# Threshold search of a mixture-of-experts router: one number per partition as its state, and GpSimd shifts the keys for ScalarE's two candidates

**Trace summary.** One profiled execution on the slowest core, in us unless ns is written; L12 is line 12 of the kernel. 1 busy time (PEld: TensorE's weight loads), 2 busy tenths in 40 slices (PEclk: granted clock), 3 DMA queues, 4 the chain that ended last, 5 costly groups with the idle time before them and its releaser, 6 DMA issues.

```text
span 1703.3 us, 35233 instructions
## 1 busy us (share of the span) xinstructions
PE 1564.6 (92%) x12686; PEld 1087.4 (64%) x12686; DVE 1102.6 (65%) x2358; ACT 843.4 (50%) x1372; POOL 746.1 (44%) x629
## 2 busy tenths in 40 slices
PE   4659999999999999995898856999999999999997
PEld 4535758485857676673787744584857576666756
DVE  7888584857576757427898887646565555546451
ACT  5645444444444444437775764444444444444452
POOL 7513524343434434136786742343434444352503
PEclk9999999999999999998899856999999999999999
DMA  8764716263534435127896652452534334352502
GB/s 264 248 204 122 146 44 130 62 130 55 121 68 104 77 95 84 16 25 169 168 224 152 197 170 43 127 112 71 116 64 103 72 96 78 89 100 67 90 4 32
DMA packets 278134, 184.71 MB, mean 108 GB/s; under 512 B 176552, under 2 KB 264752, under 8 KB 278064
## 3 DMA queue, kind: packets, MB, share of 16 engines
q1 hardware_dynamic: 247344, 141.15, 31.4%
q0 software_dynamic: 30720, 42.62, 16.3%
HBM read 91.43 MB, written 55.06 MB: 86 GB/s over the span
## 4 chain that ended last, share of the span: by engine, by line
PE 81%; DVE 10%; ACT 3%; issue 3%; POOL 2%; DMA 1%; SPq 0%; DVEq 0%; POOLq 0%; ACTq 0%
PE bank L1831 49%; PE bank L1843 25%; PE bank L1778 1%; PE bank L1810 1%; ACT xt L833 1%; DVE bank L356 1%; PE bank L1921 1%; PE bank L1719 1%; DVE bank L1570 1%; DVE xn L1157 1%; DVE xn L1308 1%; PE bank L1892 1%; PE bank L1904 1%; DVE hot_a L1405 1%; POOL w_d L580 0%
## 5 line engine op out<-in xcount | busy, mean ns | idle before, releaser
L1427 DVE SCALAR_TENSOR_TENSOR unit_buf<-bank,sc_cur,xn 128x512 f32<-128x512 f32 (+1 forms) x384 | 253.7, 661 | 371.8 <-PE bank L1831 349.8
L1831 PE MATMUL bank<-xT,rows 128*128 128x512 f16 (+1 forms) x2304 | 477.7, 343 | 1.4 <-ACT xT L940 0.8
L1831 PE MATMUL bank<-xT,w_u 128*128 128x512 f16 (+1 forms) x2304 | 478.0, 344 | 0.0
L884 ACT ACTIVATE xn<-bank,sc_cur 128x512 f32<-128x512 f32 (+1 forms) x384 | 236.2, 615 | 399.9 <-PE bank L1831 384.1
L1843 PE MATMUL bank<-w_d,xs 128*128 128x256 f16 x3840 | 423.4, 273 | 0.0
L1843 PEld LDWEIGHTS bank<-w_d,xs 128*128 128x128 f16 x3840 | 375.2, 98 | 46.5
L1831 PEld LDWEIGHTS bank<-xT,w_u 128*128 128x128 f16 x2304 | 225.4, 98 | 190.0
L1831 PEld LDWEIGHTS bank<-xT,rows 128*128 128x128 f16 x2304 | 216.3, 97 | 162.9 <-DVE w_u L1122 1.2
L508 POOL DMA_INDIRECT gat<-rows_d,id_next x160 | 169.0, 1056 | 261.7 <-issue 200.4
L1433 DVE TENSOR_TENSOR xs<-unit_buf,xs 128x512 f16<-128x512 f32 (+1 forms) x384 | 227.8, 593 | 1.6
L890 ACT ACTIVATE xs<-unit_buf 128x512 f16<-128x512 f32 (+1 forms) x384 | 211.6, 551 | 30.2 <-DVE unit_buf L1427 30.2
(11 more groups left out here) (242 smaller groups left out, 1562.8 us busy)
## 6 DMA issues: line engine op xcount, KB each, us to landing
rows_d<-rows SPq DMA_DIRECT2D x32, 512.0 KB, 4.3
raw_gu<-in_L_ffn_wg SPq DMA_DIRECT2D x16, 1024.0 KB, 6.5
raw_gu<-in_L_ffn_wu SPq DMA_DIRECT2D x16, 1024.0 KB, 9.0
raw_d<-in_L_ffn_wd SPq DMA_DIRECT2D x16, 1024.0 KB, 5.7
x_d<-xs SPq DMA_DIRECT2D x1, 8192.0 KB, 33.2
out_x<-xs SPq DMA_DIRECT2D x16, 512.0 KB, 3.9
xs<-in_L_attn_x SPq DMA_DIRECT2D x7, 1024.0 KB, 7.4
xs<-x_d SPq DMA_DIRECT2D x13, 512.0 KB, 4.8
```

Source lines behind the costliest of these rows:

```text
L884: act.activation(act_s[:, u % 2, 0:w], bank[u % 2][:, 0:w], ACT.Silu, scale=sc_cur[:, 3:4]).then_inc(S.s_ready, 1)
L1427: dve.scalar_tensor_tensor(h32[:, u % HB, 0:w], bank[2 + u % 2][:, 0:w], sc_cur[:, 4:5], act_s[:, u % 2, 0:w], mult, mult).then_inc(S.h32_ ...
L1831: mm = pe.matmul(bank[2 * m + u % 2][:, 0:wide(u)], wgu[m][:, w, k, f * P:(f + 1) * P], xT[:, a * KD + k, SPAN[c]], start=(j == 0 and k == ...
```

**Starting point.**

- median of three runs: 1704.03 us (1703.05 to 1704.36)
- the profiled execution, its time: 1705.04 us
- its span in the trace: 1703.3 us
- TensorE (PE) busy: 1564.6 us, 92%
- VectorE (DVE) busy: 1102.6 us, 65%
- ScalarE (ACT) busy: 843.4 us, 50%
- GpSimd (POOL) busy: 746.1 us, 44%
- chain that ended last: PE 81%, DVE 10%, ACT 3%, issue 3%, POOL 2%
- GpSimd's subtraction in the head, L535: 128x1024 f16<-128x1024 f32 x32, mean 2129 ns
- two such searches: about 81 to 111 us and 1025 to 1039 us of the span

**Task.**

```python
# x: (4, 2048, 256), E = 8, K = 2, D = 256, F = 1024
def ffn(x, router_w, wg, wu, wd):
    xf = x.reshape(-1, D); N = xf.shape[0]                  # 8192
    capacity = int(1.25 * N / E)                            # 1280
    probs = softmax(xf @ router_w.T)
    topw, topi = top_k(probs, K)
    topw = topw / (topw.sum(-1, keepdims=True) + 1e-6)
    fe, fw, ft = topi.reshape(-1), topw.reshape(-1), repeat(arange(N), K)
    order = lexsort((-fw, fe))                              # by expert, heaviest first
    ...
    keep = rank < capacity                                  # rank within the expert
    ...                                                     # eo = (silu(xe @ wg) * (xe @ wu)) @ wd
    return zeros_like(xf).at[st].add(eo * (sw * keep))
x = x + 0.5 * ffn(layernorm(x), ...)
x = x + attention(layernorm(x), ...)
x = x + 0.5 * ffn(layernorm(x), ...)
```

**Patch.** The state of a search is one number per partition, the threshold so far less a half, in column 56 of `steps`. The masks of VectorE subtract it and compare with an immediate; one instruction compares all 57 counts with the capacity, multiplies by the steps and sums them into the next state. So that the counts of both kinds compare with the same number, a matmul with `lift` is added to bank 2 ahead of the sums. ScalarE's two candidates take the same number as bias, on keys that GpSimd has shifted by the candidate, in two buffers by turns; the first round of a pass has constants instead. The tables are made by GpSimd at the start.

```diff
@@ constants, GpSimd
+            for k in range(BY_DVE, CUTS):
+                gs.mark(pool.memset(first_cuts[:, k - BY_DVE:k - BY_DVE + 1], (k + 1) * step_of(0) - 0.5))
+            gs.mark(pool.memset(steps[:, 0, CUTS * E:], -0.5))
+            gs.mark(pool.memset(lift[:, 0:BY_DVE * E], 0.0))
+            gs.mark(pool.memset(lift[:, BY_DVE * E:CUTS * E], N / 2 / P))
+            gs.step(pool.memset(lift[:, CUTS * E:], float(P)))
+            gs.mark(pool.tensor_scalar(slot_a[:, :], slot_a[:, :], HALF, None, sub))
+            pool.wait_ge(s_boot, 1)
             for r in range(ROUNDS):
-                gs.mark(pool.iota(cuts_at[:, r, 0:CUTS], [[RADIX ** (ROUNDS - 1 - r), CUTS]],
-                                  base=RADIX ** (ROUNDS - 1 - r), channel_multiplier=0, **small))
-            gs.step(pool.memset(cuts_at[:, :, CUTS:], 0.0))
-            gs.mark(pool.tensor_scalar(slot_a[:, :], slot_a[:, :], HALF, None, sub))
-            gs.mark(pool.tensor_scalar(cuts_at[:, :, BY_DVE:CUTS], cuts_at[:, :, BY_DVE:CUTS], 0.5, None, sub))
-            pool.wait_ge(s_boot, 1)
-            for k in range(CUTS):
-                gs.mark(pool.tensor_scalar(enough[:, k, :], sel8[:, :], float(C) - (0 if k < BY_DVE else N / 2) - NEVER,
-                                           NEVER, mult, add))
+                for k in range(CUTS):
+                    gs.mark(pool.tensor_scalar(steps[:, r, k * E:(k + 1) * E], sel8[:, :], float(step_of(r)), None, mult))
             for m, weight in enumerate((1.0, -0.5)):
                 gs.mark(pool.tensor_scalar(sel16[:, m, :], sel8[:, :], weight, None, mult))
-            for k in range(CUTS):
-                gs.mark(pool.memset(enough_t[:, k:k + 1], float(C) - (0 if k < BY_DVE else N / 2)))
@@ GpSimd, after route(S)
+            def shift_keys(S):
+
+                for r in range(2 * ROUNDS):
+                    if r % ROUNDS == 0:
+                        continue
+                    pool.wait_ge(S.masked, BY_DVE * r)
+                    pool.wait_ge(S.signed, (CUTS - BY_DVE) * (r - 1))
+                    for k in range(BY_DVE, CUTS):
+                        gs.mark(pool.tensor_scalar(shifted[:, r % 2, k - BY_DVE, :], key, float((k + 1) * step_of(r)),
+                                                   None, sub))
+                    shifted_at[S.scaled, r] = gs.n
@@ ScalarE
                 for r in range(2 * ROUNDS):
                     act.wait_ge(S.cuts_ready, r + 1)
+                    if r % ROUNDS:
+                        act.wait_ge(s_gstep, shifted_at[S.scaled, r])
                     for k in range(BY_DVE, CUTS):
-                        act.activation(masks[:, k, :], key, ACT.Sign, scale=-1.0, bias=cuts_in(r)[:, k:k + 1]).then_inc(S.signed, 1)
+                        n = k - BY_DVE
+                        at, bias = (shifted[:, r % 2, n, :], base_of(r)) if r % ROUNDS else (key, first_cuts[:, n:n + 1])
+                        act.activation(masks[:, k, :], at, ACT.Sign, scale=-1.0, bias=bias).then_inc(S.signed, 1)
@@ VectorE
                 def masks_of(r):
 
-                    at_r = cuts_in(r)
                     for k in range(BY_DVE):
-                        dve.tensor_scalar(masks[:, k, :], key, at_r[:, k:k + 1], None, ALU.is_ge).then_inc(S.masked, 1)
-                    if r % ROUNDS < ROUNDS - 1:
-                        ch.mark(dve.tensor_scalar(next_cuts[:, :], cuts_at[:, r % ROUNDS + 1, :], at_r[:, CUTS:], None, add))
-
-                def digit_of(r):
+                        dve.tensor_scalar(masks[:, k, :], key, base_of(r), float((k + 1) * step_of(r)), sub,
+                                          ALU.is_ge).then_inc(S.masked, 1)
+
+                def base_after(r, to):
 
                     dve.wait_ge(S.counted, 2 * r + 2)
-                    ch.step(dve.scalar_tensor_tensor(over[:, :], bank[2][:, 0:CUTS * E], 1.0,
-                                                     enough[:, :, :].rearrange("p k e -> p (k e)"), mult, ALU.is_ge,
-                                                     accum_out=digit[:, :]))
-
-                def cuts_of(r):
-
-                    step = float(RADIX ** (ROUNDS - 1 - r % ROUNDS))
-                    dve.scalar_tensor_tensor(cand[:, :], digit[:, :].to_broadcast([P, RADIX]), step, next_cuts[:, :],
-                                             mult, add).then_inc(S.cuts_ready, 1)
+                    return dve.scalar_tensor_tensor(over[:, :], bank[2][:, 0:CUTS * E + 1], float(C), steps[:, r % ROUNDS, :],
+                                                    ALU.is_ge, mult, accum_out=to)
+
+                def next_base(r):
+
+                    base_after(r, base_of(r + 1)).then_inc(S.cuts_ready, 1)
                     dve.wait_ge(S.cuts_ready, r + 2)
@@ TensorE
                     for k in order:
                         tally(r, k, k == order[-1])
+                        if k == 0:
+                            pe.matmul(bank[2][:, 0:CUTS * E + 1], ones_sq[:, :], lift[:, :], start=True, stop=False)
...
-                    pe.matmul(bank[2][:, 0:CUTS * E], ones_sq[:, :], parts[:, :], start=True, stop=True).then_inc(S.counted, 1)
+                    pe.matmul(bank[2][:, 0:CUTS * E], ones_sq[:, :], parts[:, :], start=False, stop=True).then_inc(S.counted, 1)
```

More of the change, by code:

```diff
@@ L54, in macaron_block @@
     BY_DVE = 5
-    NEVER = float(1 << 20)
     ONE = 1 << 23
@@ L108, in macaron_block @@
         tile_two = sb("tile_two", [P, NT, 2], b16)
-        cuts_at = sb("cuts_at", [P, ROUNDS, RADIX], f32)
-        enough = sb("enough", [P, CUTS, E], f32)
+        first_cuts = sb("first_cuts", [P, CUTS - BY_DVE], f32)
+        steps = sb("steps", [P, ROUNDS, CUTS * E + 1], f32)
+        lift = sb("lift", [P, CUTS * E + 1], b16)
         sel16 = sb("sel16", [P, 2, E], b16)
@@ L130, in macaron_block @@
         rT = sb("rT", [P, 4 * P], f32)
-        cand = sb("cand", [P, RADIX], f32)
-        next_cuts = sb("next_cuts", [P, RADIX], f32)
-        over = sb("over", [P, CUTS * E], f32)
+        over = sb("over", [P, CUTS * E + 1], f32)
         parts = sb("parts", [P, CUTS * E], b16)
-        digit = sb("digit", [P, 1], f32)
         thr_f = sb("thr_f", [P, 1], f32)
@@ L140, in macaron_block @@
         thr_all = sb("thr_all", [P, E + 1], i32)
-        enough_t = sb("enough_t", [P, CUTS], f32)
         digits = sb("digits", [P, E], f32)
@@ L186, in macaron_block @@
         back = t3[:, :, :].rearrange("p t e -> p (t e)")[:, 4 * NT:5 * NT]
+        shifted = xT[:, :, :].rearrange("p k c -> p (k c)")[:, 0:16 * P].bitcast(i16).rearrange(
+            "p (r k c) -> p r k c", r=2, k=CUTS - BY_DVE)
         RANKS_AT, TOTALS_AT = slice(P, 2 * P), slice(2 * P, 3 * P)
@@ L228, in macaron_block @@
         s_bootpe = sem("boot_steps_pe")
-        s_gstep = sem("pool_const_steps")
+        s_gstep = sem("pool_steps")
+        shifted_at = {}
         s_bootx = sem("boot_scale_steps")
@@ L333, in col, with step_of, base_of @@
             return ap[:, i:i + n] if isinstance(i, int) else ap[:, bass.ds(i, n)]
-        def cuts_in(r):
-            return cuts_at[:, 0, :] if r % ROUNDS == 0 else cand[:, :]
+        def step_of(r):
+            return RADIX ** (ROUNDS - 1 - r % ROUNDS)
+        def base_of(r):
+            return steps[:, r % ROUNDS, CUTS * E:]
         def wide(u):
@@ L547, in ffn @@
                 route(S)
+                shift_keys(S)
                 for j in range(RING):
@@ L1335, in route @@
                         amax_part(r)
-                    digit_of(r)
                     if r < ROUNDS - 1:
-                        cuts_of(r)
-                ch.step(dve.tensor_scalar(thr_f[:, :], digit[:, :], cand[:, CUTS:], float(LOWS), add, mult))
+                        next_base(r)
+                ch.step(base_after(ROUNDS - 1, thr_f[:, :]))
+                ch.step(dve.tensor_scalar(thr_f[:, :], thr_f[:, :], 0.5, float(LOWS), add, mult))
                 ch.step(dve.scalar_tensor_tensor(kT[:, :], highs, thr_f[:, :], lows, sub, add))
@@ L1347, in route @@
                     if r < 2 * ROUNDS - 1:
-                        digit_of(r)
-                        cuts_of(r)
+                        next_base(r)
                 ch.mark(dve.tensor_copy(thr_hi[:, :], bank[5][:, 0:E]))
                 dve.wait_ge(S.counted, 4 * ROUNDS)
[L1353 to L1357, removed]
+                ch.step(dve.tensor_scalar(over[:, 0:CUTS * E].rearrange("p (e k) -> p e k", e=E),
+                                          bank[2][:, 0:CUTS * E].rearrange("p (k e) -> p e k", e=E), float(C), None,
+                                          ALU.is_ge))
+                ch.step(dve.tensor_reduce(digits[:, :], over[:, 0:CUTS * E].rearrange("p (e k) -> p e k", e=E), AX.X, add))
+                ch.step(dve.scalar_tensor_tensor(thr_lo[:, :], digits[:, :], 0.5, bank[3][:, 0:E], add, add))
                 ch.step(dve.tensor_tensor(thr_all[:, 0:E], thr_hi[:, :], thr_lo[:, :], ALU.bitwise_or))
@@ L1789, in route @@
```

(4 more changed lines are left out.)

**Effect.** New time over old: 1.0147, so slower.

The changed kernel takes 1728.9 us (median of 4 runs, 1727.56 to 1729.7) against 1704.19 us before: 24.7 us slower, ratio 1.0147, 95% interval 1.0135 to 1.0159. The forecast was 1710.5 us, 1706 to 1722: the direction held, the time lies 6.9 us above the range.

A forecast was written before the change was run, and what follows sets the result against it. The prediction took the kernel, where the change acts, to be bound by a serial loop of twenty threshold-search rounds. Terms: -3.7 (instructions removed) + 5.2 (head) + 5 (shifts) = +6.5 us, giving 1710.5 us, range 1706 to 1722.

The forecast's parts named there:

- the direction: Whole kernel: slower, +6.5 us to 1710.5 us; chances slower 0.86, same 0.10, faster 0.04.
- The joined instruction: Threshold search: 16 rounds lose the candidate instruction, 3.2 us; VectorE-bound first-FFN rounds lose next_cuts, some 0.5; 3.7 us removed.
- The head: Kernel start: 35 tables instead of 7 take about 6.5 us more; less 1.4 us slack, the head comes about 5.2 us later.
- the price of a shift: Search rounds, GpSimd: a 512-column shift takes 0.85 us, below the 1.5 and 1.1 us readings; room is 0.52 us each.
- two rounds of five late by 0.65 us: Search passes: shifts lose about 0.65 us in two of five rounds, 5 us over the four passes.
- the forecast's own sum: Whole kernel, if a shift takes 1.5 us: about 1722 us.

**Why the direction held and the time was too low.**

**The joined instruction saves what was forecast.** One VectorE instruction now sums the digit and makes the next state, where two did. The forecast took 0.20 us off each of the 16 rounds that hand on a state, and half a microsecond more where VectorE itself bounds a round of the first FFN, 3.7 us in all. A round that needs no shift now lasts 2.60 us where it was 2.80; the first round of the first FFN's second pass, in which VectorE also takes maxima, 2.76 where it was 3.09. With the shift taken out, the two searches lasted 61.6 us, 16 times 0.33 us of it an addition that ScalarE needs in that kernel; without these additions they would be some 4.1 us shorter than the 60.4 before.

**The head is late by what was forecast, nearly.** The forecast was 5.2 us, because 35 small table instructions on GpSimd, where there were 7, stand in front of the first power of the layer norm. They took 8.74 us, VectorE waited 4.90 us for the power, and the search's keys came 4.58 us late. With the same tables written by five instructions (2.09 us) the keys came at 79.47 us instead of 84.95 and the kernel took 1725.07 us instead of 1728.9.

**The step that failed is the price of a shift.** A shift is GpSimd's subtraction of a candidate from the 128x512 keys, two in a round, on which ScalarE's two comparisons wait. The forecast had two readings of GpSimd's rows: 8 columns in 0.26 us and 128 columns in 0.56 us, both of one-input operations, which give 1.5 us for 512 columns; and half of a 1024-column subtraction with two inputs, 1.1 us. It then argued that one input should be cheaper than two, and took 0.85 us. A shift takes 1.49 us. The slope was right, the argument against it was not: per column the one-input shift costs more (1489 ns over 512, 2.9 ns) than the two-input subtraction (2129 ns over 1024, 2.1 ns). The number types differ (int16 here, float there); whether that is why, no run shows.

**The main cause of the slowdown is this shift, inside the loop of the search.** A pair takes 3.05 us, may start only when VectorE's masks of the round before are done, and ScalarE may not begin before it. In the first pass the four rounds with a shift last 16.06 us (88.01 to 104.07) where 2.60 us each would be 10.40: 5.66 us a pass, about 22.6 us over four passes, where 5 were forecast. With some 4 us saved and 4.6 in the head that makes 23 us, of the 23.9 between the two spans (1703.3 and 1727.2 us). Taken out by itself, with ScalarE adding its candidates at 0.33 us a round, the kernel took 1712.36 us, 16.5 us less than the 1728.9. The forecast had two rounds of five late by 0.65 us, as a late round gives the next one room. That room is there, but at this price all four rounds with a shift are late: by 2.05, 0.94, 1.46 and 1.20 us in the first pass. At 1.5 us the forecast's own sum came to about 1722 us.

**What the forecast left out is that GpSimd's shift slows VectorE.** The five masks of a round take 1.40 us alone and 1.77 to 2.38 us beside a shift, and the next shift waits for them. With all shifts made but none used the kernel took 1720.22 us, 7.9 us more than the 1712.36 without them. With the shifts let go early, so that ScalarE never waited for one, it still took 1722.92 us, and VectorE with its longer masks, 503 ns each on average, set the end of the rounds beside a shift. So the shift costs in two ways, as a wait and as contention, and where one is removed the other shows. How much of the 22.6 us of the changed kernel is the one and how much the other no run separates, as they overlap; a kernel in which GpSimd shifts and VectorE is not slowed was not run. An estimate from the rows: with a pair at 3.05 us, a round at 2.60 us and the masks still at 1.40 us, ScalarE would be late by 2.0, 0.5, 1.6 and 0.5 us in the four rounds, some 18 us in four passes. By that the price of the shift is some 13 of the 18.4 us by which the forecast was low (1710.5 us against 1728.9), and the contention some 4.6.

The Trainium skill, in "SBUF — State Buffer", section "SBUF: two separate sides", says that VectorE and GpSimd share one pair of ports, that some forms of VectorE's instructions take it as an exclusive lock for a whole instruction, and that the one which comes second is fully blocked. The trace agrees that the two engines get in each other's way (masks of 349 ns take up to 768 ns), but not with a block for the whole instruction: a mask begins at 89.15 us and ends 0.34 us later, while one GpSimd shift runs from 88.48 to 89.97 us.

**What to carry to other kernels.**

Price an operation that is new on an engine by two rows of the same operation at different widths, and do not go below that slope for a reason that no row bears out; here it gave 1.52 us, and a shift took 1.49. That it came so close is in part luck, as the two rows had other number types than the shift. Work given to GpSimd beside VectorE can be paid twice in a tight loop, as here, by its own duration and by what it does to VectorE, so ask for both before the rounds are counted. And constants made at the start are free only while no first step of the main work stands behind them on the same engine: make one wide instruction of many narrow ones, which gave back 5.5 us at the first search's keys here, or place them later, which was not run.

**What the runs showed that was not expected.**

The contention falls on VectorE and hardly on GpSimd: a shift takes 1489 ns on average in the changed kernel and 1518 ns with the shifts let go early, where the two run side by side nearly all the time, while the masks' mean goes from 349 to 503 ns. Nor is VectorE held for a whole shift. Three narrow windows of the changed kernel's timeline, inside the second round of the first search, split the merged line of five masks:

```profile
88.46 0.77 DVE L1326 TENSOR_SCALAR xn<-xn,steps 128x512 bf16<-128x512 int16 x1
88.48 1.49 POOL L510 TENSOR_SCALAR xT<-xn 128x512 int16<-128x512 int16 x1
89.15 0.34 DVE L1326 TENSOR_SCALAR xn<-xn,steps 128x512 bf16<-128x512 int16 x1
89.42 0.70 DVE L1326 TENSOR_SCALAR xn<-xn,steps 128x512 bf16<-128x512 int16 x1
```

During one shift, 88.48 to 89.97, one mask takes 0.77 us, the next its usual 0.34 us, the third 0.70 us. What decides which of them is held, no run here shows.

GpSimd's cost per instruction against its cost per column is plain in the tables of the steps: 232 ns for 8 columns in the changed kernel and 355 ns for 56 in the one with five tables, about 2.6 ns a column (123 ns over 48), so that most of a narrow one is its fixed part. The Trainium skill, "GPSIMD Engine Reference", section "Elementwise — side-by-side cycle accounting", gives 769 ns as measured for 512 elements in the best case; the 512-column shift of this kernel took 1489 ns, and the measurement decides here.
